# Attention scores of all four row groups at once, in four PSUM banks shared with the maxima, with two-deep operands and a new order of work

### What does this kernel compute?

```python
def attn(Q, K, V, ...):      # self and cross, cut to what both share
    q, k, v = (heads(t @ W) for t, W in ((Q, Wq), (K, Wk), (V, Wv)))
    scores = jnp.einsum('bhqd,bhkd->bhqk', q, k) / 4      # + rel_bias, causal (self); masked with -1e9 (cross)
    probs = jax.nn.softmax(scores, axis=-1)
    return jnp.einsum('bhqk,bhkd->bhqd', probs, v) @ Wo

def _L0_ffn_ref(x, w_gate, w_up, w_down):
    gate = fp4_linear(x, w_gate)
    y = fp4_linear(x, w_up)
    h = jax.nn.silu(gate) * y
    return fp4_linear(h, w_down)

x = x + _L0_attn_ref(_layernorm(x, axis=-1), ...)
x = x + _L0_xattn_ref(_layernorm(x, axis=-1), ctx_1024, ctx_1024, mask, ...)
x = x + _L0_ffn_ref(_layernorm(x, axis=-1), ...)
```

### Which lines change?

Maxima and transposed scores now share the same four banks, one bank for each row group, and all four row groups of a unit are issued in turn within one piece. A list (`SCORES`) fixes the order in which the units' maxima (M) and transposed scores (T) hold the banks; the next user of a bank waits for the reduction or the exponential of the one before. The operands of attention (normalised rows, their transposes, q, k, v, maxima, attention output) get two buffers each, by the parity of the sequence. TensorE now begins products with the leading halves and waits for the remainder halves only ahead of the matmuls that read them; the product of the probabilities' remainders with the values becomes a piece of its own (`vlow`). In the last MLP three of the four shared banks are used, and the MLP before it stays in bank `gu`. The steps of the pipeline are gone: the lists of all engines name sequences and are newly ordered throughout, the context of sequence b being transposed and multiplied at other places than before. The number of matmuls is unchanged. The body of the change, cut to the banks, the operands and the pieces of TensorE:

```diff
+QUAD = range(NB)
...
-        scores = stack.enter_context(nc.psum_tensor("score", [P, 2 * 512], F32))
-        score = [scores[:, n * 512:(n + 1) * 512] for n in range(2)]
-        scoreT = [pb("scoreT0"), pb("scoreT1")]
+        scores = stack.enter_context(nc.psum_tensor("score", [P, NB * 512], F32))
+        score = [scores[:, p * 512:(p + 1) * 512] for p in QUAD]
         pv = pb("pv")
         gu = pb("gu")
...
-        LAST_BANKS = {(N - 2, 0): gu, (N - 2, 1): score[0], (N - 2, 2): score[1],
-                   (N - 1, 0): scoreT[0], (N - 1, 1): pv, (N - 1, 2): scoreT[1]}
+        LAST_BANKS = {(N - 1, 0): score[0], (N - 1, 1): score[1], (N - 1, 2): score[2]}
...
+SCORES = ("M.L.0 T.A.0 M.L.1 T.A.1 M.L.2 T.A.2 M.B.0 T.B.0 M.L.3 T.A.3 M.B.1 T.B.1 M.L.4 T.A.4 M.B.2 T.B.2 M.L.5 T.A.5 "
+          "M.B.3 T.B.3 M.L.6 M.B.4 T.B.4 T.A.6 M.L.7 T.A.7 M.B.5 T.B.5 M.B.6 T.B.6 M.B.7 T.B.7").split()
...
-        khl = {s: sb(f"khl_{s}", [P, 2, 2, P], F16) for s in "AB"}
-        qm = {s: sb(f"qm_{s}", [P, 2, 2, 2, P], F16) for s in "AB"}
+        khl = {s: [sb(f"khl_{s}{n}", [P, 2, 2, P], F16) for n in range(2)] for s in "AB"}
+        qm = {s: [sb(f"qm_{s}{n}", [P, 2, 2, 2, P], F16) for n in range(2)] for s in "AB"}
...
+            def exps(b, s, p):
+                k = units_before(b, s, p)
+                act.wait_ge(sem("scoreT_full"), k // NB + 1)
+                if k >= NB:
+                    act.wait_ge(sem("probs_lo"), k - NB + 1)
+                nc.scalar.activation(probs[:, p, :], score[p], ACT.Exp).then_inc(sem("probs"), 1)
+            def leading_probs(b, s, p):
+                k = units_before(b, s, p)
                 act.wait_ge(sem("probs"), k + 1)
+                if k >= NB:
+                    act.wait_ge(sem("pv_done"), k - NB + 1)
+                nc.scalar.activation(probs_hi[:, p, :], probs[:, p, :], ACT.Copy).then_inc(sem("probs_hi"), 1)
...
+            def maximum(b, s, pair):
+                dve.wait_ge(sem("score_full"), maxima_before(b, s) + 1)
+                two = scores[:, 1024 * pair:1024 * (pair + 1)]
+                nc.vector.tensor_reduce(negmax[OF[s]][b % 2][:, 2 * pair:2 * pair + 2, 0:HB],
+                                        two.rearrange("p (b h t) -> p b h t", b=2, h=HB), AX_X, ALU.max, negate=True)\
                     .then_inc(sem("score_free"), 1)
...
+            def hi_taken(b, source):
+                pe.wait_ge(sem("%s_%s_hi" % source), b + 1)
+            def feature_major(b, s, what, w0, src, source):
+                bank, full = opened(b, (s, what))
+                w = split[OF[s], "qk"]
+                if s == "L":
+                    for c in range(2):
+                        nc.tensor.matmul(bank[:, c * P:(c + 1) * P], bqk[:, w0 + c * P:w0 + (c + 1) * P], minus16[:, :],
+                                         start=(c == 0), stop=False)
+                hi_taken(b, source)
                 for c in range(2):
-                    cols = slice(w0 + c * P, w0 + (c + 1) * P)
-                    if s == "L":
-                        nc.tensor.matmul(bank[:, c * P:(c + 1) * P], bqk[:, cols], minus16[:, :], start=True, stop=False)
                     for k in range(KT):
-                        for wx, sx in PRODUCTS:
-                            last = nc.tensor.matmul(bank[:, c * P:(c + 1) * P], split[OF[s], "qk"][:, wx, k, cols],
-                                                    src[:, sx, k, :], start=(s != "L" and k == 0 and wx + sx == 0),
-                                                    stop=(k == KT - 1 and (wx, sx) == PRODUCTS[-1]))
+                        for wx in range(2):
+                            nc.tensor.matmul(bank[:, c * P:(c + 1) * P], w[:, wx, k, w0 + c * P:w0 + (c + 1) * P],
+                                             src[:, 0, k, :], start=(s != "L" and c + k + wx == 0), stop=False)
+                taken(b, source)
+                for c in range(2):
+                    for k in range(KT):
+                        last = nc.tensor.matmul(bank[:, c * P:(c + 1) * P], w[:, 0, k, w0 + c * P:w0 + (c + 1) * P],
+                                                src[:, 1, k, :], start=False, stop=(c == 1 and k == KT - 1))
                 last.then_inc(full, 1)
...
+            def score_bank_free(kind, s, b, p):
+                place = SCORE.index((kind, s, b))
+                if place == 0:
+                    return
+                last_kind, last_s, last_b = SCORE[place - 1]
+                if last_kind == "M":
+                    pe.wait_ge(sem("score_free"), 2 * maxima_before(last_b, last_s) + p // 2 + 1)
+                else:
+                    pe.wait_ge(sem("probs"), units_before(last_b, last_s, p) + 1)
+            def open_maximum(b, s, pair):
+                for p in (2 * pair, 2 * pair + 1):
+                    score_bank_free("M", s, b, p)
                     mask_rhs = bias_q[:, HB * p:HB * (p + 1), :] if s == "L" else \
-                        maskb[:, t - SKEW["B"], :].unsqueeze(1).to_broadcast([P, HB, P])
-                    nc.tensor.matmul(score[p % 2][:, :].rearrange("p (h t) -> p h t", h=HB), identb[:, :], mask_rhs,
+                        maskb[:, b, :].unsqueeze(1).to_broadcast([P, HB, P])
+                    nc.tensor.matmul(score[p].rearrange("p (h t) -> p h t", h=HB), identb[:, :], mask_rhs,
                                      start=True, stop=False)
-            def maximum_scores(t, s, pair):
+            def maximum_scores(b, s):
                 for h in range(HB):
                     c, e = h // 2, h % 2
-                    for p in pair:
+                    for p in QUAD:
                         rows = slice(32 * p, 32 * p + 32)
-                        last = nc.tensor.matmul(score[p % 2][:, h * P:(h + 1) * P], qm[OF[s]][rows, e, 0, c, :],
-                                                khl[OF[s]][rows, 0, c, :], start=False, stop=(h == HB - 1))
-                        if h == HB - 1:
-                            last.then_inc(sem("score_full"), 1)
-            def open_transposed(t, s, pair):
-                for p in pair:
-                    k, u = units_before(t, s, p), UNITS.index((s, p))
-                    if k >= 2:
-                        pe.wait_ge(sem("probs"), k - 1)
-                    bank = scoreT[u % 2]
+                        last = nc.tensor.matmul(score[p][:, h * P:(h + 1) * P], qm[OF[s]][b % 2][rows, e, 0, c, :],
+                                                khl[OF[s]][b % 2][rows, 0, c, :], start=False, stop=(h == HB - 1))
+                last.then_inc(sem("score_full"), 1)
+            def open_transposed(b, s, pair):
+                for p in (2 * pair, 2 * pair + 1):
+                    score_bank_free("T", s, b, p)
                     if s == "A":
-                        nc.tensor.matmul(bank[:, :], ident16[:, :], biasT[:, 0, HB * p:HB * (p + 1), :], start=True, stop=False)
-                        nc.tensor.matmul(bank[:, :], ident16[:, :], biasT[:, 1, HB * p:HB * (p + 1), :], start=False, stop=False)
+                        nc.tensor.matmul(score[p], ident16[:, :], biasT[:, 0, HB * p:HB * (p + 1), :], start=True, stop=False)
+                        nc.tensor.matmul(score[p], ident16[:, :], biasT[:, 1, HB * p:HB * (p + 1), :], start=False, stop=False)
                     else:
-                        nc.tensor.matmul(bank[:, :].rearrange("p (h t) -> p h t", h=HB), maskb[:, t - SKEW["B"], :],
+                        nc.tensor.matmul(score[p].rearrange("p (h t) -> p h t", h=HB), maskb[:, b, :],
                                          identb[:, :].unsqueeze(1).to_broadcast([P, HB, P]), start=True, stop=False)
-            def transposed_scores(t, s, pair):
+            def transposed_scores(b, s):
                 for h in range(HB):
-                    for p in pair:
+                    for p in QUAD:
                         rows = slice(32 * p, 32 * p + 32)
-                        nc.tensor.matmul(scoreT[p % 2][:, h * P:(h + 1) * P], row[rows, h, :], mT[s][rows, :],
+                        nc.tensor.matmul(score[p][:, h * P:(h + 1) * P], row[rows, h, :], mT[s][b % 2][rows, :],
                                          start=False, stop=False)
-                for c in range(2):
-                    for kp, qp in PRODUCTS:
-                        for p in pair:
+                for kp, qp in PRODUCTS:
+                    if qp:
+                        taken(b, ({"A": "L", "B": "B"}[s], "q"))
+                    if kp:
+                        taken(b, ({"A": "L", "B": "B"}[s], "k"))
+                    for c in range(2):
+                        for p in QUAD:
                             rows = slice(32 * p, 32 * p + 32)
-                            done = c == 1 and (kp, qp) == PRODUCTS[-1]
-                            last = nc.tensor.matmul(scoreT[p % 2][:, 2 * c * P:2 * (c + 1) * P], khl[s][rows, kp, c, :],
-                                                    qm[s][rows, :, qp, c, :], start=False, stop=done)
```

(332 more changed lines are left out.)

2771 lines of the change are left out of this document (1201 added, 1570 removed), and 24 rows, old and new, of the table USES.

### What does the profiler show before the change?

How to read it: one execution, slowest core, us unless ns; L and a number is a source line. 1 busy time by engine, 2 the same in 40 slices (tenths; PEclk the granted TensorE clock), 3 DMA queues, 4 the chain that set the end, 5 groups by cost and what they waited for, 6 DMA issues and landing times.

```text
span 290.3 us, 7792 instructions; the slowest of 8 cores (284.7 to 290.3 us)
## 1 busy us (share of the span) xinstructions
PE 248.5 (86%) x3082; PEld 166.4 (57%) x3082; DVE 212.7 (73%) x455; ACT 185.5 (64%) x404; POOL 171.8 (59%) x232
## 2 busy tenths in 40 slices
PE   0694797878999999999999999999999979748775
PEld 0572384565678667666766676667667645324343
DVE  2697999967778568878966885687689478384571
ACT  3878664885887876688767767777385935433310
POOL 5506539487665835869289569558766775924100
PEclk9999559979999999999999999999999999795755
DMA  4799200000000000000000000000000000000000
GB/s 113 214 284 298 96 3 0 1 2 2 0 2 2 2 5 2 2 0 2 2 23 2 2 0 20 1 2 20 3 2 2 18 2 0 23 0 18 0 18 18
DMA packets 8633, 8.79 MB, mean 30 GB/s; under 512 B 979, under 2 KB 7700, under 8 KB 8598
## 3 DMA queue, kind: packets, MB, share of 16 engines
q1 hardware_dynamic: 8598, 8.30, 9.9%
HBM read 7.25 MB, written 1.05 MB: 29 GB/s over the span
## 4 chain that ended last, share of the span: by engine, by line
PE 61%; DVE 9%; POOL 7%; ACT 6%; SPq 6%; DMA 5%; issue 4%; POOLq 0%; ACTq 0%; DVEq 0%
PE gu L2025 7%; PE scoreT L1988 6%; PE work L1923 6%; PE work L1935 6%; PE pv L2003 5%; PE work L2044 5%; DMA ctxt<-ctx 5%; PE score L1948 4%; PE work L1911 4%; PE scoreT L1981 3%; POOL probs_lo L463 2%; PE score L1957 2%; PE scoreT L1973 2%; PE scoreT L1970 2%; PE scoreT L1971 2%
## 5 line engine op out<-in xcount | busy, mean ns | idle before, releaser
L463 POOL TENSOR_TENSOR probs_lo<-probs,probs_hi 128x512 f16<-128x512 f32 x64 | 76.7, 1209 | 35.3 <-ACT probs_hi L786 35.0
L779 ACT ACTIVATE probs<-scoreT 128x512 f32<-128x512 f32 x64 | 36.5, 594 | 16.2 <-PE scoreT L1988 16.0
L786 ACT ACTIVATE probs_hi<-probs 128x512 f16<-128x512 f32 x64 | 39.1, 630 | 0.4
L2044 PE MATMUL work<-wd,hqT 128*128 128x256 f16 (+1 forms) x144 | 22.7, 318 | 8.1 <-DVE hqT L1368 8.1
L2025 PE MATMUL gu<-wgu,xqT 128*128 128x512 f16 (+1 forms) x114 | 27.1, 375 | 1.0 <-DVE xqT L1368 0.9
L2044 PEld LDWEIGHTS work<-wd,hqT 128*128 128x128 f16 (+1 forms) x144 | 14.8, 110 | 14.7 <-issue 5.8
L1404 DVE TENSOR_REDUCE negmax_A<-score 128x8 bf16<-128x1024 f32 x16 | 19.5, 1219 | 2.6 <-PE score L1957 2.3
L1404 DVE TENSOR_REDUCE negmax_B<-score 128x8 bf16<-128x1024 f32 x16 | 19.5, 1220 | 1.7 <-PE score L1957 1.5
L1923 PE MATMUL work<-xnT_A,split_qk_A 128*128 128x128 f16 x192 | 16.8, 243 | 0.0
L426 POOL TENSOR_TENSOR mlp<-mlp 128x704 f32<-128x704 f32 x7 | 11.7, 1670 | 8.3 <-ACT mlp L723 8.3
L2025 PEld LDWEIGHTS gu<-wgu,xqT 128*128 128x128 f16 x114 | 10.6, 100 | 10.4 <-DVE xqT L1368 1.2
(11 more groups left out here) (256 smaller groups left out, 714.7 us busy)
## 6 DMA issues: line engine op xcount, KB each, us to landing
out<-outt SPq DMA_DIRECT2D x8, 128.0 KB, 1.7
ctxt<-ctx SPq DMA_DIRECT2D x1, 896.0 KB, 13.7
xt<-x SPq DMA_DIRECT2D x1, 768.0 KB, 8.8
mlp<-w_down SPq DMA_DIRECT2D x1, 704.0 KB, 9.3
mlp<-w_gate SPq DMA_DIRECT2D x1, 640.0 KB, 8.9
mlp<-w_up SPq DMA_DIRECT2D x1, 640.0 KB, 9.7
raw_qk_A<-wqk_a SPq DMA_DIRECT2D x1, 512.0 KB, 5.8
raw_qk_B<-wqk_b SPq DMA_DIRECT2D x1, 512.0 KB, 10.3
```

Source lines behind the costliest of these rows:

```text
L463: nc.gpsimd.tensor_tensor(probs_lo[:, u % 4, :], probs[:, u % 4, :], probs_hi[:, u % 4, :], ALU.subtract).then_inc(sem("probs_lo"), 1)
L779: nc.scalar.activation(probs[:, u % 4, :], scoreT[u % 2][:, :], ACT.Exp).then_inc(sem("probs"), 1)
L786: nc.scalar.activation(probs_hi[:, u % 4, :], probs[:, u % 4, :], ACT.Copy).then_inc(sem("probs_hi"), 1)
L2044: last = nc.tensor.matmul(bank[:, 0:D], hqT[0:w, sx, k, :], wd[0:w, wx, k, :], start=(k == 0 and wx + sx == 0), stop=(k == FT - 1 and (wx, ...
```

### How fast was the old version?

| | before |
|---|---|
| time, median of 3 (range) | 292.07 us (289.48 to 293.28) |
| span of the profiled execution, slowest core; all cores | 290.3 us; 284.7 to 290.3 |
| busy of the span: TensorE, VectorE, ScalarE, GpSimd | 248.5, 212.7, 185.5, 171.8 us |
| mean granted clock of TensorE, slowest core | 0.922 |
| matmuls of transposed scores with 256 columns, 32 rows | 384, 286 and 268 ns each from issue to end |
| matmuls of maxima and of row terms with 128 columns, 32 rows | 256 and 256, 216 to 222 ns each |
| exponential of one row group, 128x512 on ScalarE | 64, 594 ns each |
| leading half of the same | 64, 630 ns each |
| TensorE in the last 36 us | 23.3 us busy, granted clock 0.65 |

### What did the forecast say?

The prediction took TensorE to bound the kernel from 120 to 170 us; from 292 us it took 12 (256-column products), 3 (128-column matmuls) and 2 (shorter waits), and added 5 of new waits: 280 us, range 268 to 293.

### Faster or slower?

Change in run time: -4.1%.

The changed kernel takes 279.82 us (278.86 to 282.6) against 291.97 us before, ratio 0.9587 with a 95% interval of [0.9515, 0.9658]: 12 us less. The profiled execution has a span of 277.0 us on its slowest core, where before it was 290.3 us. Some executions are longer, with a lower granted clock on one die (the longest of the kernel before took 315.7 us, with 0.80 on one core), so every ratio is taken from the other executions alone, while times in us are medians of all.

A forecast was written before the change was run, and what follows sets the result against it.

The forecast's parts named there:

- main cause: In attention's 32-row matmuls: four row groups at once instead of two cut TensorE's streaming time, 12 us plus 3 us.
- The term of the 256-column products: Products of keys and queries: 384 matmuls drop from 62 to about 31 ns each on four row groups, 12 us less.
- The term of the 128-column matmuls: Maxima and row terms: 512 matmuls go from about 29 to 16 ns, 6 us, counted as 3 for existing overlap.
- Time taken from TensorE counts there: From 120 to 170 us TensorE is the bound, matmuls covering 48.95 of 50 us, until VectorE (38.8 us) stands next.
- Leading halves first: With two-deep operands, removes no matmul, only shortens TensorE's waits at the start and in the last MLPs, perhaps 2 us.
- The new waits: Sixteen units' maxima and transposed scores cycle on shared banks; VectorE and ScalarE, working in order, are sometimes late: 5 us added.
- The tail: End of the kernel, where half-clock products and single chains rule: claimed to stay, with no change counted.
- The way to the other side: ScalarE and VectorE over 6 us late in most cycles, TensorE idles, clock drops: about 300 us; slower given 0.13.

The follow-up runs named there:

- run 799: Not a run label but a count: the changed kernel has run 799 of its matmuls by 70 us; the kernel before reaches that number only at 85 us.

### Why was the prediction right, and which steps of it missed?

The forecast was 280 us, from 292 - 12 - 3 - 2 + 5, and the kernel took 279.8. The direction and the main cause were right. The size came out to 0.2 us by luck: what the row groups save and what the new order costs were both taken too small, with opposite signs. The argument from a full TensorE was stronger than the profile allowed, and it put the gain at the wrong time.

**The main cause.** TensorE runs the 32-row matmuls of a unit's four row groups in one piece, and not as two pairs with opening matmuls of the full array between them. Two runs of the changed kernel open the second pair of banks late; one keeps the four together, the other puts these openings between the pairs. Together it ran at 0.976 of the kernel before, apart at 1.0403: 19 us, more than the whole gain of 12. TensorE's busy time differed by 22 us (232.1 against 254.1). It is the openings between that cost: with the pairs one right behind the other the kernel took 280.6 us (0.9575, against 0.9587 for four at once), and TensorE was busy for only 5.4 us more. The Trainium skill says in "TensorEngine Tiling (Array Packing)", Key Properties, that different tiles can load weights and multiply in parallel; the traces agree, with 24 products of 256 columns in 0.76 us on four groups and twelve in 0.75 us on two.

**The term of the 256-column products** (384 x 31 ns = 12 us) was right: 32 ns each after, 62 ns before.

**The term of the 128-column matmuls** was taken as 3 us, because one place in the trace of the kernel before showed maxima of one unit and row terms of another already overlapping. It was mis-sized. Row terms went from 29 to 14 ns, and sixteen maxima take the 0.33 us that eight had taken. Over sixteen units that is 16 x (0.23 + 0.33) = 9 us; the overlap that I had seen holds for 9 of the 32 groups of eight maxima. With the 12 us this gives 21.

**"Time taken from TensorE counts there"**, argued from matmuls covering 48.95 of 50 us between 120 and 170 us, failed as a rule. With 6.9 us of opening matmuls left out, the kernel before won 0.9 us (0.9969 [0.993, 1.0009], not clear of nothing), and the changed kernel 1.3 us by its ratio, also within the noise. Twenty microseconds added to the MLP of the changed kernel, on the other hand, cost 19.2 us. So TensorE sets the pace, but closely with the other engines: with the cut, TensorE of the kernel before was without a matmul for 6.1 of the 150 us from 70 to 220, where it had been for 3.2. Which waits take the small cuts is not shown. The busy time can hide some of it: twelve products are counted 0.81 us while the next matmul starts after 0.75 us, so a shorter stall would not be seen. The Trainium skill says in "Perfetto Trace Analysis", Identifying the Most-Contended Engine, that matmul busy time is not a good measure of how close TensorE is to its roofline. This case agrees so far: matmuls covered 146.8 of 150 us, and 6.9 us less of them gave 0.9 us.

**The place of the gain.** The prediction set it in the full middle and gave the start no more than a part of 2 us. The traces show the other way round: the kernel before had 21.6 us of its first 70 without a matmul, the changed kernel has run 799 matmuls by then and not 590, and most of the 13 us are won by 80 us. In the middle the row groups save their time as forecast, but the new order loses about as much there: with the pairs kept apart it needs 219 us for the last four fifths of the work, where the kernel before needs 207 (an estimate from the starts in the timelines, by columns). The early lead is not the order's alone either: by the same estimate the first fifth ends at 79.8 us with the pairs apart and at 73.2 with the four together, both opened late, and at 69.0 in the changed kernel, against 80.1 before.

**Leading halves first, "perhaps 2 us".** For the kernel before that was right: with this part alone it took 291.25 us, ratio 0.9951, 1.4 us less. For the new order it was wrong by far: when the products wait for both halves again, the changed kernel takes 307.89 us, 28 us more, and TensorE waits 22.3 us for the probabilities' remainders. The early start is what the new order rests on, and not a small extra.

**The new waits, 5 us.** If the row groups are worth as much in the changed kernel as in the two runs that open late, the shared banks, the new lists, the second buffers and the early start together gave back 19 - 12 = 7 us, where I had a net of 3 us (5 of waits less 2). In the middle, from 70 to 220 us, TensorE's time without a matmul rose from 3.2 to 12.9 us, and its granted clock fell from 1.00 to 0.95, which the prediction didn't count. That these 7 us belong to the bank cycle is argued from the waits (maxima for k, opening products for the reduction, values for the leading halves); no run has the new lists with separate banks, since all eight are taken. What the second buffers alone do was not tried.

**The tail** was expected to stay. From the last division of cross-attention to the end it took 36.9 us before (253.4 to 290.3) and 38.6 us after (238.4 to 277.0), so the gain lies ahead of it.

**The way to the other side**, exponentials and maxima more than 6 us late in most cycles, did not come: TensorE's longest wait for a reduction that held a bank was 1.0 us. Another wait can eat the gain all the same: with both halves awaited, TensorE waited up to 6.2 us for GpSimd's remainders, and the kernel became slower than before by 5%.

### What carries over to other kernels?

When operands have 32 rows, issue all four row groups in one piece, with no full-array matmul between them; neighbouring pairs overlap in part, and here they were no slower. A matmul busy share near 100% is a reason to test TensorE's work, by a cut and by an addition of known size, not a proof that every microsecond counts: here 7 us less gave about 1 us and 20 us more cost 19. Compare early and late stretches of both kernels too: a change meant for the middle can show its gain at the start. A fixed order and the early starts that it relies on are one change: the early starts gave 1.4 us in the old order, and without them the new one is 5% slower than the kernel before.

### What did the runs show of the hardware that I had not expected?

Two row groups don't wait for the two before them. In the run with pairs one right behind the other, a unit's 24 products took 0.99 us, between 0.76 us for four at once and 2 x 0.75 us for pairs with a full-array matmul between.

A wait of 1.6 us cost its length and more. Timeline of the changed kernel, with the idle time ahead in brackets, and its windows:

```profile
144.49 0.66 PE L1779 MATMUL work<-ident,ctxt 128*128 128x128 f32 x2 [1.59 <-DVE xnT_B L1273]
144.94 1.06 PE L1798 MATMUL work<-xnT_B,split_qk_B 128*128 128x128 f16 x8
```

```profile
142.50:144.40 1.90, 0.39 (x17) 0.22 (x16) 1.87 (x4) 1.17 (x3) 1.47 (x2) 1.00 0.00 0
144.40:147.80 3.40, 3.31 (x23) 2.73 (x24) 3.37 (x6) 1.74 (x4) 2.83 (x4) 0.51 0.02 5
147.80:152.00 4.20, 4.07 (x76) 2.74 (x74) 3.35 (x7) 2.67 (x5) 1.51 (x1) 0.99 0.00 0
```

After the pause TensorE was granted the lower of its two levels, 1.2 GHz, for 3.4 us: the eight matmuls of 128 columns took 0.85 us from start to the next group, and 0.45 us where the clock was full (128.63 to 129.08). The lost half of 3.4 us is about as much again as the wait of 1.59 us.
